# Ten padded tables, a new order of unit 0's table work, and a last unit whose layers are interleaved

## The chip, the cores and the metric

The kernel runs on one core of a Trainium2 chip. The metric is device time in microseconds (us). The engines are TensorE (PE in the profile), VectorE (DVE), ScalarE (ACT), GpSimd (POOL) and SyncE (SP); the last only issues DMAs here.

## The reference

A recommendation tower over 2048 rows: 26 embedding look-ups of width 128, the dot products of every pair among the 27 vectors (dense features and embeddings), and three layers behind them.

```python
e = jnp.stack([tbl_f[ids[:, f]] for f in range(26)], axis=1)
combined = jnp.concatenate([dense[:, None, :], e], axis=1)         # 2048 x 27 x 128
inter = jnp.einsum('bfd,bgd->bfg', combined, combined)
z = jnp.concatenate([dense, inter[:, iu0, iu1]], axis=1)           # pairs i < j: 351
h = jnp.concatenate([z, dense], axis=1)                            # 607 wide
h = jnp.maximum(h @ W_top1 + b_top1, 0.0)                          # 607 x 512
h = jnp.maximum(h @ W_top2 + b_top2, 0.0)                          # 512 x 256
y = h @ W_top3                                                     # 256 x 1
```

Ten of the tables (`HOT`: 2, 3, 6, 8, 9, 12, 22 to 25) have 1000 rows; the others have 1250 to 125000.

## The kernel before

The 2048 rows are 16 tiles of 128, worked in 8 units of two tiles (an even and an odd one). Each engine runs an order of its own, written out by hand, and semaphores join them.

Cold tables (16): POOL gathers rows with indirect DMAs (L299), one for each tile and table, 256 in all, paced by `keep_pace`. PE turns them in five runs a tile (`turn(t, r)`, L351) into the one PSUM bank `t_ps`, and ACT copies them to `xT` (`copy_cold`, L679). In unit 0 the last run of tile 1 holds gathers 29 to 31 of the unit, counted from 0.

Hot tables (10): each is loaded once as 125 partitions of 8 rows (4 KB a partition) into `stage` (SP, L252). ACT rounds it to `hot_high` (`table_part`, L657), and DVE subtracts to get the rest, `hot_low`, in place of `stage` (`cut_table`, L521). For each unit and table PE spreads the indices over the partitions, two tables at a time (`spread_indices`, L326, into `s_ps`), DVE compares them with the row numbers `row_of` to a one-hot of 8 x 256 columns (`one_hot`, L517, two buffers), and PE multiplies low and high parts by it, 16 matmuls of 256 columns (`look_up(u, h)`, L339, into `l_ps`). ACT copies each pair of tables to `xT` (`copy_hot`, L669). In unit 0, look-up h needs table h cut.

A one-hot for table h waits for look-up h - 2 (two buffers) and, for even h, for the spread of its pair; a spread waits for both one-hots of the pair before. `stage` shares its place with `hot_low`.

SP issues in this order: the indices, the hot indices, tables 0 and 1, two dense tiles, tables 2 to 9, a small array, then dense tile 2; the weights wait for look-up 8 of unit 0.

Products: `gram(t, c)` (L369), four chunks of 16 matmuls a tile, copied out by ACT (L690) and DVE (L534) to `zg`. `pack` on DVE (L541, L546) transposes and compacts them to `zc`, PE turns that (`turn_z`, L377), ACT rounds it (`copy_z`, L699) and DVE cuts it (`cut_z`, L554).

Layers: `layer(u, i)` with i = 0 to 3 is the first layer in four parts of 128 outputs (12 matmuls: three chunks of pairs and one of dense features, each in three products of high and low parts, L381 to L383), i = 4, 5 the second in two parts (12 matmuls each), i = 6 is y (8 small matmuls, L424). ACT applies bias and relu, twice for the first layer (`h1_high`, L716, and `h1`, L717), and DVE cuts the rest (`cut_h`, L566). All layers use the one bank `h_ps`, except the first layer of the last unit, which uses the two banks of `g_ps`. The layers of a unit are placed between the look-ups of the next two units, so that PE has other work while ACT and DVE finish them. Behind unit 7 nothing follows; the order there, on PE, is layers 4, 5 and 6 of unit 6, then `last_first_layer` (dense chunks, turn of z of tile 15, the 36 other matmuls of the first layer), then layers 4, 5 and 6 of unit 7.

Of the kernel before, what the change touches and what calls it, by code (L numbers as in the profile page):

```python
# [5 lines left out]
F32 = mybir.dt.float32  # L6
# [10 lines left out]
HOT_TABLE = 1000  # L17
HOT_ROWS = 8
HOT_P = HOT_TABLE // HOT_ROWS
# [32 lines left out]
def dlrm_tower(nc, dense, ids, hot_ids, tables, w_pairs, w_dense, w_dense2, w2, small, y):  # L52
# [8 lines left out]
    HOT_PAIRS = NH // 2  # L61
# [31 lines left out]
    with ExitStack() as ctx:  # L93
# [14 lines left out]
        row_of = sb("row_of", [HOT_P, HOT_ROWS])  # L108
# [4 lines left out]
        with nc.sbuf_tensor("stage", [HOT_P, NH, HOT_ROWS * D], F32) as stage:  # L113
            pass
        hot_low = sb("hot_low", [HOT_P, NH, HOT_ROWS * D], F32R)
        hot_high = sb("hot_high", [HOT_P, NH, HOT_ROWS * D], F32R)
        with nc.sbuf_tensor("ones", [P, P], F32) as ones:
            pass
        onehot = [sb(f"onehot{i}", [HOT_P, HOT_ROWS, UNIT], F32R) for i in range(ONEHOTS)]
# [114 lines left out]
        def _(sp):  # L234
# [33 lines left out]
        def _(pool):  # L268
# [5 lines left out]
                      allow_small_or_imprecise_dtypes=True).then_inc(rows_numbered, 1)  # L274

# [29 lines left out]
        def _(pe):  # L305
# [85 lines left out]

            def layer(u, i):
                out = hidden_place(u, i)
# [9 lines left out]
                elif u < UNITS - 1 or i > M1:  # L403
# [6 lines left out]
                elif i < M1 + M2:  # L410
                    cols = slice(P * (i - M1), P * (i - M1 + 1))
# [3 lines left out]
                    for k in range(M1):  # L415
                        last = in_parts(out, w2_high[:, k, cols], w2_low[:, k, cols], h1_high[:, k, :],
                                        h1_low[:, k, :], k == 0, k == M1 - 1)
# [10 lines left out]
            def last_first_layer():  # L428

                u = UNITS - 1  # L430
# [7 lines left out]
                for i in range(M1):  # L438
                    for q in range(PQ):
                        last = hidden_chunk(u, i, q, False, q == PQ - 1)  # L440
                    last.then_inc(h_done, 1)
# [4 lines left out]
            for u in range(UNITS):  # L446
# [53 lines left out]
            for i in range(M1, LAYERS):  # L500
                layer(UNITS - 2, i)
            last_first_layer()
            for i in range(M1, LAYERS):
                layer(UNITS - 1, i)

        @block.vector
        def _(dve):
            def one_hot(u, h):
                n = NH * u + h
                if h % 2 == 0:  # L510
                    dve.wait_ge(spread, HOT_PAIRS * u + h // 2 + 1)
# [3 lines left out]
                here = s_ps[0:HOT_P, h % 2, :].unsqueeze(1).to_broadcast([HOT_P, HOT_ROWS, UNIT])  # L515
                rows = row_of[:].unsqueeze(2).to_broadcast([HOT_P, HOT_ROWS, UNIT])
# [60 lines left out]
            one_hot(0, 0)  # L577
            dve.memset(zc[:, PAIR_ROWS:], 0.0)
            for a in range(2):
# [267 lines left out]
```

## Time and profile before

| | us |
|---|---|
| median of 3 runs | 436.4 (435.78 to 436.57) |
| the profiled execution | 437.08, its span 435.3 |
| PE busy | 397.5 (91% of the span), 3344 matmuls |
| VectorE busy | 298.8 (69%) |
| ScalarE busy | 189.8 (44%) |
| GpSimd busy | 246.8 (57%) |

The page cuts the span in 40 slices of 10.9 us. PE is at 9 tenths or more in nearly all of them after the seventh, and at 5 to 8 tenths in the first six; the DMA share is 4 to 7 tenths in the first five and 1 to 2 from then on. PE's granted clock is full except in slices four to six. The rows on which the prediction rests come in numbered groups below; a row of a timeline gives start, duration, engine, line, operation, tiles, shapes and count, and in brackets how long the engine sat idle before it and for whom.

### The profile page before, as it was taken

Reading aid. Unit: us, or ns where it says so; the run is one execution under the profiler, and the core shown is the slowest. Engines: PE = TensorE matmul, PEld = TensorE weight load, DVE = VectorE, ACT = ScalarE, POOL = GpSimd, SP = SyncE. Lnnn points to the kernel's source line nnn. Section 1 sums busy time; section 2 is a strip of 40 time slices with the busy share of each in tenths; the row PEclk is TensorE's granted clock in tenths of the full one; section 3 lists DMA queues with packets and bytes.
Section 4 is the critical chain, followed back from the end, with each engine's and each line's share of the span. In section 5 each row is a group of like instructions: output and inputs, shape, how many; then the busy total and the mean of one; then the engine's idle time right before and its main releaser. Section 6 shows DMA issues by size and latency. Waiting matters only on the chain.

```text
span 435.3 us, 8172 instructions
## 1 busy us (share of the span) xinstructions
PE 397.5 (91%) x3344; PEld 388.6 (89%) x3344; DVE 298.8 (69%) x290; ACT 189.8 (44%) x411; POOL 246.8 (57%) x263
## 2 busy tenths in 40 slices
PE   0667589889999999999999999999999999999975
PEld 0656489889999999999999999999999999999974
DVE  5786664998678756978578756877487847872631
ACT  2234336344643355324643365334634365345622
POOL 5364746566656565666666566656666665663000
PEclk9996779999999999999999999999999999999999
DMA  5444731111111111111111111211121111111000
GB/s 131 140 157 146 225 90 50 50 44 54 44 50 50 44 48 44 50 50 49 50 50 44 44 49 44 56 44 49 44 56 47 45 44 44 50 42 32 2 2 1
DMA packets 13616, 25.58 MB, mean 59 GB/s; under 512 B 4846, under 2 KB 7614, under 8 KB 13580
## 3 DMA queue, kind: packets, MB, share of 16 engines
q0 software_dynamic: 8192, 16.79, 14.9%
q1 hardware_dynamic: 5292, 8.27, 5.9%
q8 instruction: 27, 0.44, 0.4%
q14 instruction: 9, 0.07, 0.1%
q10 hardware_dynamic: 96, 0.00, 0.0%
HBM read 25.04 MB, written 0.01 MB: 58 GB/s over the span
## 4 chain that ended last, share of the span: by engine, by line
PE 84%; DMA 6%; SPq 6%; DVE 2%; ACT 1%; issue 1%; DVEq 0%
PE l_ps L339 31%; PE g_ps L369 25%; PE t_ps L351 6%; DMA stage<-in_tbl 6%; SPq L252 5%; PE h_ps L381 5%; PE h_ps L382 5%; PE h_ps L383 5%; PE s_ps L326 2%; PE h_ps L424 2%; PE t_ps L377 1%; DVE onehot L517 1%; PE g_ps L381 1%; DVE zf L541 0%; ACT h L721 0%
## 5 line engine op out<-in xcount | busy, mean ns | idle before, releaser
L299 POOL DMA_INDIRECT emb<-in_tbl,idx x256 | 246.0, 961 | 149.6 <-issue 55.7
L517 DVE TENSOR_TENSOR onehot<-s_ps,row_of 125x2048 fp32r<-125x2048 f32 x80 | 180.6, 2286 | 25.0 <-PE s_ps L326 22.0
L369 PE MATMUL g_ps<-xT 128*123 128x108 f32 x1024 | 116.6, 271 | 0.0
L369 PEld LDWEIGHTS g_ps<-xT 128*123 128x123 f32 x1024 | 113.8, 188 | 0.3 <-ACT xT L669 0.2
L339 PE MATMUL l_ps<-onehot,hot_low 125*128 125x256 f32 x640 | 97.6, 296 | 14.6 <-DVE hot_low L521 7.0
L339 PEld LDWEIGHTS l_ps<-onehot,hot_low 125*128 125x128 f32 x640 | 84.1, 196 | 17.6 <-DVE hot_low L521 8.4
L339 PE MATMUL l_ps<-onehot,hot_high 125*128 125x256 f32 x640 | 93.3, 291 | 0.0
L339 PEld LDWEIGHTS l_ps<-onehot,hot_high 125*128 125x128 f32 x640 | 86.0, 199 | 0.0
L690 ACT COPY zg<-g_ps 27x216 f32<-27x216 f32 x160 | 52.6, 329 | 46.5 <-PE g_ps L369 45.3
L669 ACT COPY xT<-l_ps 128x512 f32<-128x512 f32 x40 | 31.9, 797 | 92.8 <-PE l_ps L339 92.8
L534 DVE COPY zg<-g_ps 27x216 f32<-27x216 f32 x96 | 36.9, 384 | 41.1 <-PE g_ps L369 40.2
L679 ACT COPY xT<-t_ps 128x384 f32<-128x384 f32 (+1 forms) x80 | 48.4, 605 | 17.9 <-PE t_ps L351 17.3
L351 PE MATMUL t_ps<-ident,emb 128*128 128x128 f32 x272 | 44.3, 279 | 2.3 <-issue 1.3
L351 PEld LDWEIGHTS t_ps<-ident,emb 128*128 128x128 f32 x272 | 33.0, 147 | 2.7 <-issue 1.4
L566 DVE TENSOR_TENSOR h_low<-h,h_high 128x256 fp32r<-128x256 f32 x32 | 13.6, 425 | 29.8 <-ACT h L717 29.5
L381 PE MATMUL h_ps<-z_high,wz_low 128*128 128x256 f32 (+1 forms) x112 | 33.9, 303 | 0.0
L541 DVE STREAM_TRANSPOSE zf<-zg 128x864 f32<-128x864 f32 x16 | 30.6, 1910 | 1.9 <-DVE zg L534 0.5
L382 PE MATMUL h_ps<-z_low,wz_high 128*128 128x256 f32 (+1 forms) x112 | 31.6, 282 | 0.0
L383 PE MATMUL h_ps<-z_high,wz_high 128*128 128x256 f32 (+1 forms) x112 | 31.5, 282 | 0.0
L326 PE MATMUL s_ps<-hot_idx,ident 80*128 80x256 f16 x80 | 16.4, 287 | 13.2 <-DVE onehot L517 9.3
L657 ACT CAST hot_high<-stage 125x1024 fp32r<-125x1024 f32 x10 | 10.5, 1046 | 32.0 <-DMA stage<-in_tbl 32.0
L381 PEld LDWEIGHTS h_ps<-z_high,wz_low 128*128 128x128 f32 (+1 forms) x112 | 21.2, 190 | 1.0 <-issue 1.0
(49 smaller groups left out, 287.7 us busy)
## 6 DMA issues: line engine op xcount, KB each, us to landing
stage<-in_tbl SPq DMA_DIRECT2D x10, 500.0 KB
emb<-in_tbl,idx POOLq DMA_INDIRECT x256, 2.5
emb<-in_r_dense_features SPq DMA_DIRECT2D x16, 64.0 KB, 2.0
wz<-in_W_pairs SPq DMA_DIRECT2D x1, 512.0 KB
w2s<-in_W_top SPq DMA_DIRECT2D x1, 512.0 KB, 10.4
wz<-in_W_dense SPq DMA_DIRECT2D x1, 256.0 KB
wd<-in_W_dense SPq DMA_DIRECT2D x1, 256.0 KB
wz<-in_W_pairs SPq DMA_DIRECT2D x1, 216.0 KB
```

Source lines behind the costliest of these rows:

```text
L299: pool.indirect_dma_start(emb[:, t % 2, place, :], None, tables[f][:, :], bass.IndirectOffsetOnAxis(ap=idx[:, t, f:f + 1], axis=0)).then_i ...
L339: last = pe.matmul(l_ps[:, h % 2, :], part[:, h, P * k:P * (k + 1)], onehot[(NH * u + h) % ONEHOTS][:, k, :], start=(part is hot_low and k ...
L351: last = pe.transpose(bank[:, n, :], emb[:, t % 2, place, :], ident[:])
L369: last = pe.matmul(g_ps[c % 2][0:TALL, i, 0:WIDE], four.rearrange("d s f -> d (s f)")[:, 0:TALL], four[:, :, 0:FEATS], start=True, stop=True)
L381: pe.matmul(out, w_low, x_high, start=start, stop=False)
L382: pe.matmul(out, w_high, x_low, start=False, stop=False)
L383: return pe.matmul(out, w_high, x_high, start=False, stop=stop)
L517: dve.tensor_tensor(onehot[n % ONEHOTS][:], here, rows, ALU.is_equal).then_inc(onehot_ready, 1)
L534: last = dve.tensor_copy(*gram_out(t, j, c))
L669: act.copy(xT[:, :, :, place:place + 2], l_ps[:].rearrange("d h (a s) -> d a s h", a=2)).then_inc(hot_out, 1)
L679: act.copy(xT[:, t % 2, :, places[0]:places[-1] + 1], t_ps[:, 0:len(places), :].rearrange("d f s -> d s f")).then_inc(emptied, 1)
L690: last = act.copy(*gram_out(t, j, c))
```

## The change

Four things are done.

1. The ten hot tables are padded on the host from 1000 to 1024 rows and stacked into one array, so a table is 128 partitions of 8 rows. `stage`, `hot_low`, `hot_high`, `row_of` and the one-hots have 128 partitions in place of 125.
2. Unit 0's work on tables is reordered. DVE makes both one-hots of the first pair before any subtraction, then cuts tables 0 to 2, and cuts table h + 1 after one-hot h (before: table h). ACT rounds tables 0 to 3 ahead of its first copy (before: 0 and 1), and each later table two steps sooner. The two memsets of `xT`'s padding go from DVE to POOL, ahead of its gathers.
3. In units 2 to 7, `turn(even, 1)` and its ACT copy stand ahead of layer 4 of the unit two back (before: behind it).
4. The end is woven: the second layer of unit 7 takes each part of the first as soon as it is cut, in `l_ps` and `s_ps`, and unit 6's layers 5 and 6 stand between.

```diff
-HOT_TABLE = 1000
-HOT_P = HOT_TABLE // HOT_ROWS
...
+    laid["hot_tables"] = _np.stack([
+        _np.pad(laid[f"tbl_{f}"], ((0, P * HOT_ROWS - laid[f"tbl_{f}"].shape[0]), (0, 0))) for f in HOT])
...
-            for h, f in enumerate(HOT):
-                sp.dma_start(stage[:, h, :], tables[f].rearrange("(p k) d -> p (k d)", k=HOT_ROWS)
+            for h in range(NH):
+                sp.dma_start(stage[:, h, :], hot_tables[h].rearrange("(p k) d -> p (k d)", k=HOT_ROWS)
...
         def hidden_place(u, i):
-            if u == UNITS - 1 and i < M1:
+            if u < UNITS - 1:
+                return h_ps[:, 0:UNIT]
+            if i < M1:
                 return g_ps[i // 2][:, 4 * (i % 2):4 * (i % 2) + 2, :].rearrange("m a s -> m (a s)")
-            return h_ps[:, 0:UNIT]
+            return (l_ps, s_ps)[i - M1][:, 0, :]
...
@@ gpsimd, ahead of the gathers
+            for a in range(2):
+                last = pool.memset(xT[:, a, :, FEATS:ROWS], 0.0)
+            last.then_inc(pads_zero, 1)
...
@@ tensor
+            def second_chunk(u, i, k, start, stop):
+                cols = slice(P * i, P * (i + 1))
+                return in_parts(hidden_place(u, M1 + i), w2_high[:, k, cols], w2_low[:, k, cols], h1_high[:, k, :],
+                                h1_low[:, k, :], start, stop)
...
                     pe.wait_ge(h_ready, (LAYERS - 1) * (u + 1))
+                    pe.wait_ge(y_copied, u)
...
+            def last_first_part(i):
+                for q in range(PQ):
+                    last = hidden_chunk(UNITS - 1, i, q, False, q == PQ - 1)
+                last.then_inc(h_done, 1)
+
+            def last_second_part(k):
+                pe.wait_ge(h_cut, M1 * (UNITS - 1) + k + 1)
+                for i in range(M2):
+                    last = second_chunk(UNITS - 1, i, k, k == 0, k == M1 - 1)
+                    if k == M1 - 1:
+                        last.then_inc(h_done, 1)
+
+            def last_layers():
+                layer(UNITS - 2, M1)
                 pe.wait_ge(out_act, CHUNKS * TILES)
                 pe.wait_ge(out_dve, dve_chunks(TILES - 1, CHUNKS - 1))
                 pe.wait_ge(dense_cut, UNITS)
                 for i in range(M1):
-                    hidden_chunk(u, i, PQ, True, False)
+                    hidden_chunk(UNITS - 1, i, PQ, True, False)
                 turn_z(TILES - 1)
+                layer(UNITS - 2, M1 + 1)
                 pe.wait_ge(z_cut, TILES)
+                last_first_part(0)
+                last_first_part(1)
+                last_second_part(0)
+                last_first_part(2)
+                last_second_part(1)
+                last_first_part(3)
+                last_second_part(2)
+                layer(UNITS - 2, M1 + M2)
+                last_second_part(3)
+                layer(UNITS - 1, M1 + M2)
...
                 look_up(u, 1)
+                turn(even, 1)
                 if u >= 2:
                     layer(u - 2, M1)
-                turn(even, 1)
...
@@ vector, ahead of the loop over units
             one_hot(0, 0)
+            one_hot(0, 1)
             dve.memset(zc[:, PAIR_ROWS:], 0.0)
-            for a in range(2):
-                last = dve.memset(xT[:, a, :, FEATS:ROWS], 0.0)
-            last.then_inc(pads_zero, 1)
-            cut_table(0)
-            one_hot(0, 1)
-            cut_table(1)
+            for h in range(3):
+                cut_table(h)
...
@@ scalar
-            table_part(0)
-            table_part(1)
+            for h in range(4):
+                table_part(h)
...
@@ scalar, the end
+            layer(UNITS - 2, M1)
+            copy_z(TILES - 1)
+            layer(UNITS - 2, M1 + 1)
+            for i in range(M1):
+                layer(UNITS - 1, i)
+            layer(UNITS - 2, M1 + M2)
             for i in range(M1, LAYERS):
-                layer(UNITS - 2, i)
-            copy_z(TILES - 1)
-            for i in range(LAYERS):
                 layer(UNITS - 1, i)
```

## Rows read from the trace of the kernel before

**Rows 1.** Windows: stretch, length, busy us of each engine, clock, DMA share, GB/s

```profile
0.00:60.00 60.00, 33.86 (x195) 30.22 (x196) 40.97 (x29) 17.94 (x22) 33.56 (x38) 0.86 0.51 157
...
85.00:405.00 320.00, 318.65 (x2770) 315.15 (x2769) 231.94 (x225) 147.83 (x328) 197.10 (x209) 1.00 0.18 46
```

**Rows 2.** The chain in order of time: start, duration, what

```profile
26.78 25.98 DMA stage<-in_tbl
...
55.14 3.78 PE l_ps L339 x16
...
124.66 1.93 PE l_ps L339 x16
```

**Rows 3.** Timeline of ScalarE: the first table's rounding

```profile
9.28 1.04 ACT L657 CAST hot_high<-stage 125x1024 fp32r<-125x1024 f32 x1 [7.18 <-DMA stage<-in_tbl]
```

**Rows 4.** Windows of 3.4 us in unit 0, the columns of Rows 1

```profile
29.50:32.90 3.40, 2.22 (x17) 2.05 (x18) 3.27 (x2) 0.86 (x2) 1.58 (x2) 1.00 0.49 164
32.90:36.30 3.40, 1.49 (x11) 1.21 (x12) 2.44 (x2) 1.54 (x2) 2.60 (x3) 1.00 0.40 142
36.30:39.70 3.40, 2.32 (x12) 1.91 (x10) 2.25 (x3) 1.55 (x2) 1.99 (x3) 0.51 0.47 160
...
49.90:53.30 3.40, 2.44 (x13) 1.86 (x11) 1.17 (x1) 0.52 (x1) 1.89 (x2) 0.52 1.05 258
```

**Rows 5.** Timeline of VectorE, 0 to 90 us

```profile
4.66 2.29 DVE L517 TENSOR_TENSOR onehot<-s_ps,row_of 125x2048 fp32r<-125x2048 f32 x1 [0.78 <-PE s_ps L326]
...
7.06 1.27 DVE L580 MEMSET xT<- 128x640 f32 x2
...
17.97 2.29 DVE L517 TENSOR_TENSOR onehot<-s_ps,row_of 125x2048 fp32r<-125x2048 f32 x1 [1.11 <-PE l_ps L339]
20.33 1.23 DVE L521 TENSOR_TENSOR hot_low<-stage,hot_high 125x1024 fp32r<-125x1024 f32 x1
21.47 2.28 DVE L517 TENSOR_TENSOR onehot<-s_ps,row_of 125x2048 fp32r<-125x2048 f32 x1
...
80.90 4.49 DVE L517 TENSOR_TENSOR onehot<-s_ps,row_of 125x2048 fp32r<-125x2048 f32 x2
```

**Rows 6.** Timeline of TensorE, unit 0

```profile
14.10 2.06 PE L339 MATMUL l_ps<-onehot,hot_low 125*128 125x256 f32 x8
...
58.72 1.05 PE L351 MATMUL t_ps<-ident,emb 128*128 128x128 f32 x4
59.61 2.27 PE L369 MATMUL g_ps<-xT 128*123 128x108 f32 x16
```

**Rows 7.** Timeline of GpSimd, 0 to 90 us

```profile
3.65 1.24 POOL L299 DMA_INDIRECT emb<-in_tbl,idx  x1 [2.18 <-DMA idx<-in_ids]
...
19.39 0.94 POOL L299 DMA_INDIRECT emb<-in_tbl,idx  x1 [0.30 <-issue]
20.63 1.74 POOL L299 DMA_INDIRECT emb<-in_tbl,idx  x1 [0.30 <-issue]
```

**Rows 8.** Timeline of TensorE, 412 to 435 us

```profile
412.52 0.36 PE L381 MATMUL h_ps<-h_high,w_low 128*128 128x256 f32 x1
...
419.45 0.49 PE L377 MATMUL t_ps<-ident,zc 128*128 128x128 f32 x3
421.10 0.39 PE L381 MATMUL g_ps<-z_high,wz_low 128*128 128x256 f32 x1 [1.16 <-DVE z_low L554]
...
425.39 0.28 PE L383 MATMUL g_ps<-z_high,wz_high 108*128 108x256 f32 x1
427.06 0.39 PE L381 MATMUL h_ps<-h_high,w_low 128*128 128x256 f32 x1 [1.39 <-DVE h_low L566]
...
431.63 1.02 PE L424 MATMUL h_ps<-small_s,h 128*128 128x1 f32 x8 [0.66 <-ACT h L721]
```

**Rows 9.** Timeline of VectorE, 415 to 416 us

```profile
415.62 0.35 DVE L546 COPY zc<-zf 128x364 f32<-128x364 f32 x1
```

**Rows 10.** The page's DMA issues: tiles, queue, kind, count, KB each, us to landing

```profile
emb<-in_r_dense_features SPq DMA_DIRECT2D x16, 64.0 KB, 2.0
```

More of the change, by code:

```diff
@@ L49, in pair_rows, with dlrm_tower @@
     return out
-def dlrm_tower(nc, dense, ids, hot_ids, tables, w_pairs, w_dense, w_dense2, w2, small, y):
+def dlrm_tower(nc, dense, ids, hot_ids, hot_tables, tables, w_pairs, w_dense, w_dense2, w2, small, y):
     B, D = dense.shape
@@ L60, in dlrm_tower @@
     LAYERS = M1 + M2 + 1
-    HOT_PAIRS = NH // 2
+    PAIRS = NH // 2
     assert D == P
@@ L107, in dlrm_tower @@
         ident16 = sb("ident16", [P, P], F16)
-        row_of = sb("row_of", [HOT_P, HOT_ROWS])
+        row_of = sb("row_of", [P, HOT_ROWS])
         emb = sb("emb", [P, 2, NC + 1, D])
         xT = sb("xT", [P, 2, P, ROWS])
-        with nc.sbuf_tensor("stage", [HOT_P, NH, HOT_ROWS * D], F32) as stage:
+        with nc.sbuf_tensor("stage", [P, NH, HOT_ROWS * D], F32) as stage:
             pass
-        hot_low = sb("hot_low", [HOT_P, NH, HOT_ROWS * D], F32R)
-        hot_high = sb("hot_high", [HOT_P, NH, HOT_ROWS * D], F32R)
+        hot_low = sb("hot_low", [P, NH, HOT_ROWS * D], F32R)
+        hot_high = sb("hot_high", [P, NH, HOT_ROWS * D], F32R)
         with nc.sbuf_tensor("ones", [P, P], F32) as ones:
             pass
-        onehot = [sb(f"onehot{i}", [HOT_P, HOT_ROWS, UNIT], F32R) for i in range(ONEHOTS)]
+        onehot = [sb(f"onehot{i}", [P, HOT_ROWS, UNIT], F32R) for i in range(ONEHOTS)]
         zg = [sb(f"zg{a}", [P, FEATS, ROWS]) for a in range(2)]
@@ L415, in layer @@
                     for k in range(M1):
-                        last = in_parts(out, w2_high[:, k, cols], w2_low[:, k, cols], h1_high[:, k, :],
-                                        h1_low[:, k, :], k == 0, k == M1 - 1)
+                        last = second_chunk(u, i - M1, k, k == 0, k == M1 - 1)
                     last.then_inc(h_done, 1)
@@ L499, in _ @@
                 gram(odd, 3)
-            for i in range(M1, LAYERS):
-                layer(UNITS - 2, i)
-            last_first_layer()
-            for i in range(M1, LAYERS):
-                layer(UNITS - 1, i)
+            last_layers()
         @block.vector
@@ L510, in one_hot @@
                 if h % 2 == 0:
-                    dve.wait_ge(spread, HOT_PAIRS * u + h // 2 + 1)
+                    dve.wait_ge(spread, PAIRS * u + h // 2 + 1)
                 if n >= ONEHOTS:
                     dve.wait_ge(looked_up, n - ONEHOTS + 1)
-                here = s_ps[0:HOT_P, h % 2, :].unsqueeze(1).to_broadcast([HOT_P, HOT_ROWS, UNIT])
-                rows = row_of[:].unsqueeze(2).to_broadcast([HOT_P, HOT_ROWS, UNIT])
+                here = s_ps[0:P, h % 2, :].unsqueeze(1).to_broadcast([P, HOT_ROWS, UNIT])
+                rows = row_of[:].unsqueeze(2).to_broadcast([P, HOT_ROWS, UNIT])
                 dve.tensor_tensor(onehot[n % ONEHOTS][:], here, rows, ALU.is_equal).then_inc(onehot_ready, 1)
@@ L602, in _ @@
                 else:
-                    cut_table(4)
+                    cut_table(5)
                 one_hot(u, 5)
                 if u == 0:
-                    cut_table(5)
+                    cut_table(6)
                 if u == 1:
@@ L741, in _ @@
                     weight_part(1)
+                copy_cold(even, 1)
                 if u >= 2:
                     layer(u - 2, M1)
-                copy_cold(even, 1)
                 if u:
@@ L831 @@
     laid["W_pairs"] = pairs[_np.array(rows)]
+    laid["hot_tables"] = _np.stack([
+        _np.pad(laid[f"tbl_{f}"], ((0, P * HOT_ROWS - laid[f"tbl_{f}"].shape[0]), (0, 0))) for f in HOT])
+    for f in HOT:
+        del laid[f"tbl_{f}"]
     laid["W_dense"] = w1[0:D]
@@ L842 @@
     y = nc.dram_tensor("out_y", (B, 1), _mybir.dt.float32, kind="ExternalOutput").ap()
-    dlrm_tower(nc, aps["r_dense_features"], aps["ids"], aps["hot_ids"], [aps[f"tbl_{f}"] for f in range(NF)],
+    dlrm_tower(nc, aps["r_dense_features"], aps["ids"], aps["hot_ids"], aps["hot_tables"],
+               [aps.get(f"tbl_{f}") for f in range(NF)],
                aps["W_pairs"], aps["W_dense"], aps["W_dense2"], aps["W_top2"], aps["small"], y)
```

45 lines of the change are left out of this document (15 added, 30 removed).

## The prediction

> **What bounds the kernel now.** I read the windows by stage first [rows 1]. From 85 to 405 us TensorE (PE) is busy 318.65 of 320 us: there it is the bound, and an edit helps only if it takes work from PE. In the first 60 us it is busy 33.86, so 26 us of idle time are to be had there if their cause goes. Then the chain in order of time [rows 2]: up to 52.76 us (26.78 + 25.98) it is the table transfers; after that come a rounding on ScalarE (ACT), a subtraction on VectorE (DVE) and, at 55.14, the last look-up on PE. So unit 0 runs at the pace at which ten tables arrive: the rounding of table 0 starts at 9.28 [rows 3], table 9 lands at 52.76, one every 4.83 us (43.5 / 9). Why so slow is in the windows of [rows 4]: from 29.5 to 32.9 us the 16 DMA engines are busy 0.49 and move 164 GB/s, though SP has tables queued; from 49.9 to 53.3, with the weights (128 partitions) in flight, the share is 1.05 at 258 GB/s. In the steady stretch, gathers alone take 0.18 [rows 1], so the tables take about 0.49 - 0.18 = 0.31 of the engines, which is 5 of 16. A table has 125 partitions, and 5 is the largest number up to 16 that divides 125. The Trainium skill (DMA: Bandwidth & Descriptors, "Why a DMA increments its semaphore by 16 and not by 1") has this as its rule: a DMA issued by SP is split over the largest number of engines up to 16 that divides the outermost size of both sides. By that rule, the trace agrees, with its 0.31.
> The tail after 412.5 us is one serial string: PE stops for each ACT or DVE step between two layers. Its rows stand at edit 4.
>
> **Edit 1: tables padded to 128 partitions.** A table now moves 524 instead of 512 KB, but over all 16 engines. The window at a share of 1.05 moved 258 GB/s with gathers; less the steady 46 GB/s [rows 1, 4] that leaves 212, or 2.5 us a table. Bounds: 3.2 us (524 KB at the 164 GB/s of the window with tables) and 1.5 us (4.83 x 5 / 16). I take 2.5, as that window shows 128 partitions in flight. Rounding, subtraction and one-hot run over the same elements per partition and keep their times; so do the look-up matmuls (the last rival weighs that).
> What is late next? DVE has one one-hot and one subtraction for each table. A one-hot takes 2.20 us up to the next start (4.49 for two, less the 2.29 of the last), a subtraction 1.14 (20.33 to 21.47) [rows 5]. Together that is 3.34 us, more than 2.5: DVE becomes the bound of unit 0.
>
> **Edit 2: the new order in unit 0.** On DVE the two one-hots of the first pair come first, then three subtractions; ACT rounds four tables before its first copy out of PSUM. I follow DVE from its first one-hot at 4.66 [rows 5], which waits for no table:
> - The second one-hot starts at 6.86. The two memsets of `xT` (1.27 us from 7.06) have left the queue, the small one of `zc` (at most 0.2 us, 7.06 - 6.86) stays. So the first subtraction starts at 9.15, if table 0 is in by 8.1. Now its rounding starts at 9.28, on 5 engines and issued at 1.7; I take it as in time, and if it keeps its 9.28 this costs 1.2 us.
> - The first look-up starts at 9.15 + 1.23 + 0.05 = 10.43 instead of 14.10, and at half clock as before: from 14.10 to the DVE start at 17.97 that it released are 3.87 us [rows 5, 6]. So the third one-hot starts at 14.3. Tables 1 and 2 are cut under that cover.
> - One-hots 2 to 9 start every 3.34 us: the last at 14.3 + 7 x 3.34 = 37.7, done at 40.0.
> - PE then spreads the next indices (0.4 us at most) and does look-up 9 in 1.93 us at full clock [rows 2]: the first turn of tile 1 starts at 42.3 instead of 58.72 [rows 6].
> Gain in the head: 16.4 us. A table is needed every 3.34 us, so even 3.2 us would be hidden. SP's later issues move up too: the weights' wait for look-up 8 ends near 35 us, and they are in long before unit 1 wants them.
> The memsets moved to GpSimd (POOL) stand ahead of its gathers. POOL sits idle for 2.18 us before the first of them, waiting for the indices [rows 7], and the pair took DVE 1.27: I take zero. Were POOL three times slower, seven gathers would start some 1.6 us late; the eighth waits for the first look-up (14.3) in any case, so that too is hidden.
>
> **Edit 3: turn(even, 1) ahead of the layer in units 2 to 7, on PE and ACT.** PE has 1.35 us of idle time in 320 to recover [rows 1]. What the turn needs, an ACT copy, is done while look-up 1 runs (1.93 us), so it should not wait either. I take zero; bounds -0.2 and, with a late copy in each of six units, +0.3 x 6 = 1.8 us.
>
> **Edit 4: the last unit's layers.** Matmuls of 256 columns run every 0.12 us: 36 of them from 421.10 to 425.39 + 0.12 [rows 8]. The new order:
> - 412.52: 24 matmuls (layer 4 of unit 6, then the dense part, which no longer stands behind y) end at 415.4.
> - The turn of z needs the packed z, ready at 415.62 + 0.35 [rows 9]. It starts at 416.05 instead of 419.45, and 3 + 12 matmuls (layer 5 of unit 6) carry PE to 417.8. That covers the cut of z, due 421.10 - 419.45 = 1.65 us after the turn's start, at 417.7.
> - Parts 0 and 1 of the first layer, 18 matmuls, to 420.0. A part's cut reaches PE 427.06 - 425.51 = 1.55 us after the part's end (two ACT steps, one DVE step), so second part 0 starts at 420.45: 0.45 us idle remain.
> - 6, 9, 6, 9 and 6 matmuls: 424.8; y of unit 6, 1.0 us: 425.8; the last 6: 426.5. The cuts of parts 1 to 3 come at 421.5, 423.85 and 425.7, all covered.
> - ACT on the last half and the step to y take 0.82 us (0.66 idle [rows 8] and 0.16 of pipeline): y starts at 427.3 instead of 431.63.
> Gain in the tail: 4.3 us. Bounds: 3.3, if ACT comes 0.5 us late at two of these seams, and 4.75, if the 0.45 goes as well. PE's new wait for `y_copied` ahead of the last y holds nothing: that ACT copy follows the y of unit 6 and is done by 426.1.
>
> **The sum.** The profiled execution took 437.08 us with a span of 435.3 and lies 0.7 us above the median of 436.4. It would take 437.08 - 16.4 - 4.3 = 416.4, and the median becomes 436.4 - 20.7 = 415.7.
>
> **Rivals.**
> - The clock falls in unit 0 as it does now. It reads 1.00 in a window in which PE is busy 2.22 of 3.40 us and in the next with 1.49; then it reads 0.51 [rows 4]. PE has, in each new step of 3.34 us, a look-up (1.93) and about 0.4 of turns and spreads: 2.3 us, like the window after which it held. That is close enough to leave it open. A pair of look-ups at half clock takes 2 x 3.8 [rows 2] + 1.4 = 9 us on PE against 6.7 on DVE, +2.3 for each fall, and +1.9 if it catches the last look-up: 418 to 422. The Trainium skill (TensorE: Matmul & The Clock Gate, "Why this matters for your kernels") asks for no idle gap above about 3 us; by that advice no fall comes after 14.3, and the time stays at the forecast.
> - POOL becomes the bound. Its gathers start 1.25 us apart, and one that met a subtraction took 1.74 instead of 0.94 [rows 7]. From 14.3, 25 gathers end at 45.5; with seven such meetings at 51.1. Given 2.0 us from issue to landing [rows 10], the last turn of tile 1, due near 51.3 (9 us after its first, as now), is 1 to 2 us late: 417.2. Beside it, the Trainium skill (SBUF — State Buffer, "SBUF: two separate sides") has GpSimd and a DVE operation with two SBUF inputs exclude one another. By that rule the three subtractions in a row hold only gathers that are not needed before 17 us.
> - It does not do what it says: the transfers are held by HBM or their 4 KB rows, not by 5 of 16 engines. Then table 9 still lands at 52.8 and only the tail is gained: 436.4 - 4.3 = 432.1. The 258 GB/s window speaks against it.
> - Slower: a look-up matmul costs more with all 128 rows, in eight units, most of them with nothing to hide it. From 20.7 us / 1,280 matmuls = 16 ns each it eats the gain; at 20 ns the kernel takes 441. For it speaks only that no row shows a 128-row look-up. Against it: 16 matmuls with 125 rows take 1.93 us, 0.12 each [rows 2], and those with 128 in the tail the same 0.12 [rows 8].
>
> **How the numbers follow.** Forecast as summed, 413.8 to 418: 0.70. A clock that falls, 418 to 422: 0.13. POOL or a late first table, 417 to 419: 0.08. No wider transfers, 432: 0.05. Slower, 441: 0.02. Something unseen: 0.02. The low end is the forecast less 0.45 in the tail, less 0.4 for the first products behind look-up 9 (an estimate: their 2.27 us [rows 6] lie partly at half clock now), less 1.0 if the clock rises earlier than it does now: 413.8. The high end takes in two falls, or one that catches the last look-up: 420.5. About 0.2% (0.9 us) is what a measurement of this kernel can tell from no change. Faster 0.96, same 0.01, slower 0.03.
>
> **What would show it.** Right: the roundings of tables start every 2 to 3 us and end by 30 us, with a DMA share near 1; DVE has no gap from 14 to 40 us; the first turn of tile 1 starts near 42 us; the steady look-ups still take 1.93 us; the last y starts 14.8 us after the tail's first layer matmul, against 431.63 - 412.52 = 19.1 now. Wrong: roundings still 4.8 us apart (third rival), matmuls at half pace between 20 and 42 us (first), PE waiting for gathers at the last turn of tile 1 (second), look-ups above 1.93 us in the steady units (fourth).

## The result, and the profile after

The changed kernel takes 417.97 us at the median of 9 runs, the kernel before 435.85 in the runs beside it: a ratio of 0.9591, 95% interval 0.9577 to 0.9606. That is 17.9 us less, where 20.7 were forecast; the forecast was 415.7, its range 413.8 to 420.5. The profiled execution took 419.28 us with a span of 417.2. One of the nine runs took 651.03 us at a granted clock of 0.563, a slow state that some runs of the kernel before show too, and the ratio here and below is that of the fast runs alone.

The page of the changed kernel:

```profile
PE 391.9 (94%) x3344; PEld 384.4 (92%) x3344; DVE 297.3 (71%) x288; ACT 188.9 (45%) x411; POOL 250.1 (60%) x265
...
PEclk9999998999999999999999999999999999999998
DMA  7915322111121111112121211111111111111000
GB/s 244 374 41 169 106 52 58 46 50 46 50 54 38 49 48 50 46 41 57 39 57 39 59 43 46 50 41 51 46 52 52 43 47 42 52 42 40 2 0 2
...
PE 86%; DVE 9%; issue 2%; DMA 1%; POOL 1%; ACT 1%; SPq 0%; DVEq 0%; POOLq 0%
```

The table loads now fill the first two slices (10.4 us each), at 244 and 374 GB/s; before, no slice ahead of the weights went above 157. On the chain, the 6% of table transfers are gone and DVE has 9%, so DVE took their place as the bound of unit 0. Its timeline, with the line numbers of the changed kernel (one_hot is L541, cut_table L545):

```profile
4.71 4.49 DVE L541 TENSOR_TENSOR onehot<-s_ps,row_of 128x2048 fp32r<-128x2048 f32 x2 [0.78 <-PE s_ps L329]
9.14 1.20 DVE L545 TENSOR_TENSOR hot_low<-stage,hot_high 128x1024 fp32r<-128x1024 f32 x1
...
14.30 2.29 DVE L541 TENSOR_TENSOR onehot<-s_ps,row_of 128x2048 fp32r<-128x2048 f32 x1 [1.47 <-PE l_ps L342]
16.51 1.22 DVE L545 TENSOR_TENSOR hot_low<-stage,hot_high 128x1024 fp32r<-128x1024 f32 x1
17.65 2.28 DVE L541 TENSOR_TENSOR onehot<-s_ps,row_of 128x2048 fp32r<-128x2048 f32 x1
...
37.65 2.28 DVE L541 TENSOR_TENSOR onehot<-s_ps,row_of 128x2048 fp32r<-128x2048 f32 x1
```

Behind the row at 14.30 none up to 37.65 has an idle time in brackets, and the one-hots stand 3.34 us apart (23.35 / 7). The shape of the instructions is now 128 partitions, their durations are those of [rows 5]. ScalarE's roundings (L676) show when the tables land:

```profile
6.63 1.04 ACT L676 CAST hot_high<-stage 128x1024 fp32r<-128x1024 f32 x1 [4.53 <-DMA stage<-in_hot_tables]
8.21 1.04 ACT L676 CAST hot_high<-stage 128x1024 fp32r<-128x1024 f32 x1 [0.53 <-DMA stage<-in_hot_tables]
10.53 1.04 ACT L676 CAST hot_high<-stage 128x1024 fp32r<-128x1024 f32 x1 [1.27 <-DMA stage<-in_hot_tables]
12.27 1.05 ACT L676 CAST hot_high<-stage 128x1024 fp32r<-128x1024 f32 x1 [0.69 <-DMA stage<-in_hot_tables]
```

One table in 1.9 us (5.64 / 3). The later roundings stand behind other work of ACT and wait for no table. TensorE (look_up is L342, the turn L354):

```profile
10.45 2.05 PE L342 MATMUL l_ps<-onehot,hot_low 128*128 128x256 f32 x8 [0.58 <-issue]
...
42.13 0.60 PE L354 MATMUL t_ps<-ident,emb 128*128 128x128 f32 x4
...
49.06 0.52 PE L354 MATMUL t_ps<-ident,emb 128*128 128x128 f32 x3 [1.42 <-DMA emb<-in_tbl,idx]
...
52.75 0.52 PE L354 MATMUL t_ps<-ident,emb 128*128 128x128 f32 x3 [1.47 <-DMA emb<-in_tbl,idx]
...
61.94 1.20 PE L342 MATMUL l_ps<-onehot,hot_low 128*128 128x256 f32 x8
...
68.65 1.89 PE L342 MATMUL l_ps<-onehot,hot_low 128*128 128x256 f32 x8 [1.87 <-DVE onehot L541]
```

The first turn of tile 1 starts at 42.13, 16.6 us sooner than in [rows 6]. But PE then waits twice, 2.89 us in all, for gathers. GpSimd's timeline says why:

```profile
14.47 0.94 POOL L302 DMA_INDIRECT emb<-in_tbl,idx  x1 [2.06 <-PE l_ps L342]
...
18.85 0.95 POOL L302 DMA_INDIRECT emb<-in_tbl,idx  x1 [0.30 <-issue]
20.10 1.77 POOL L302 DMA_INDIRECT emb<-in_tbl,idx  x1 [0.30 <-issue]
...
23.43 1.77 POOL L302 DMA_INDIRECT emb<-in_tbl,idx  x1 [0.30 <-issue]
```

From gather 7 at 14.47 on, each gather starts 0.30 us behind the end of the one before, so nothing else holds GpSimd. From 16.96 to 36.77 every other gather is long, 1.77 us: the one that starts while DVE is in a subtraction (19.85, 23.18 and so on, each 1.2 us long). There are seven such, the first of them 1.59 us long.

The tail on PE:

```profile
398.31 0.36 PE L384 MATMUL h_ps<-h_high,w_low 128*128 128x256 f32 x1
...
401.93 0.52 PE L380 MATMUL t_ps<-ident,zc 128*128 128x128 f32 x3 [0.55 <-DVE zc L570]
...
406.34 0.39 PE L384 MATMUL l_ps<-h_high,w_low 128*128 128x256 f32 x1 [0.31 <-DVE h_low L590]
...
413.16 1.45 PE L431 MATMUL h_ps<-small_s,h 128*128 128x1 f32 x8 [0.62 <-ACT h L740]
```

Three waits are left of what was a serial string: 0.55, 0.31 and 0.62 us. The last y starts 14.85 us after the tail's first matmul (19.11 before, [rows 8]), though it takes 1.45 us itself where it took 1.02.

Where the 17.9 us come from can be followed by the lead over the kernel before: 16.6 us at the first turn of tile 1; 14.9 at look-up 0 of unit 1, 13.3 at look-up 3, 14.2 at the tail's first matmul, 18.5 at the last y and 18.1 in the span. Two rows of the kernel before for this:

```profile
76.87 1.19 PE L339 MATMUL l_ps<-onehot,hot_low 125*128 125x256 f32 x8
...
85.93 1.20 PE L339 MATMUL l_ps<-onehot,hot_low 125*128 125x256 f32 x8
```

### The profile page after: what moved, and what is told of

Read it like the earlier page. It is cut to its first block, busy times and chain, and to the rows that moved or that the text cites. A ratio compares the mean times of both kernels' runs of the same rounds, so it can differ in the third digit from the quotient of the medians.

```text
span 417.2 us, 8171 instructions
## 1 busy us (share of the span) xinstructions
PE 391.9 (94%) x3344; PEld 384.4 (92%) x3344; DVE 297.3 (71%) x288; ACT 188.9 (45%) x411; POOL 250.1 (60%) x265
## 4 chain that ended last, share of the span: by engine, by line
PE 86%; DVE 9%; issue 2%; DMA 1%; POOL 1%; ACT 1%; SPq 0%; DVEq 0%; POOLq 0%
PE l_ps L342 33%; PE g_ps L372 26%; PE t_ps L354 6%; DVE onehot L541 5%; PE h_ps L384 5%; PE h_ps L385 5%; PE h_ps L386 5%; PE s_ps L329 2%; DVE hot_low L545 2%; PE h_ps L431 2%; PE t_ps L380 1%; DVE zf L565 1%; POOL emb L302 1%; DMA emb<-in_tbl,idx 1%; DMA hot_raw<-in_hot_ids 1%
## 5 line engine op out<-in xcount | busy, mean ns | idle before, releaser
L541 DVE TENSOR_TENSOR onehot<-s_ps,row_of 128x2048 fp32r<-128x2048 f32 x80 | 180.4, 2285 | 25.0 <-PE s_ps L329 23.3
L342 PE MATMUL l_ps<-onehot,hot_low 128*128 128x256 f32 x640 | 95.7, 293 | 5.1 <-DVE onehot L541 2.7
L342 PE MATMUL l_ps<-onehot,hot_high 128*128 128x256 f32 x640 | 91.2, 286 | 0.0
L342 PEld LDWEIGHTS l_ps<-onehot,hot_low 128*128 128x128 f32 x640 | 82.8, 193 | 7.0 <-ACT xT L688 3.5
L342 PEld LDWEIGHTS l_ps<-onehot,hot_high 128*128 128x128 f32 x640 | 84.1, 195 | 0.0
L354 PE MATMUL t_ps<-ident,emb 128*128 128x128 f32 x272 | 43.1, 274 | 3.5 <-DMA emb<-in_tbl,idx 2.9
L354 PEld LDWEIGHTS t_ps<-ident,emb 128*128 128x128 f32 x272 | 32.0, 144 | 4.1 <-issue 2.4
L385 PEld LDWEIGHTS h_ps<-z_low,wz_high 128*128 128x128 f32 (+1 forms) x112 | 21.4, 191 | 0.0
```

The source lines that it names most:

```text
L342: last = pe.matmul(l_ps[:, h % 2, :], part[:, h, P * k:P * (k + 1)], onehot[(NH * u + h) % ONEHOTS][:, k, :], start=(part is hot_low and k ...
L354: last = pe.transpose(bank[:, n, :], emb[:, t % 2, place, :], ident[:])
L385: pe.matmul(out, w_high, x_low, start=False, stop=False)
L541: dve.tensor_tensor(onehot[n % ONEHOTS][:], here, rows, ALU.is_equal).then_inc(onehot_ready, 1)
```

## The experiments

**e1: the padding alone.** The kernel before with edit 1 and nothing else. Beside the stack on the host and `HOT_P = P`, this is the line:

```diff
-                sp.dma_start(stage[:, h, :], tables[f].rearrange("(p k) d -> p (k d)", k=HOT_ROWS)
+                sp.dma_start(stage[:, h, :], hot_tables[h].rearrange("(p k) d -> p (k d)", k=HOT_ROWS)
```

> The kernel before with its ten hot tables padded to 128 partitions in one array; no order changed. Theory (a table moves over 5 of 16 DMA engines before, over all 16 after): the tables land within some 12 us, DVE becomes the bound of unit 0, the first look-up starts near 12.0 us (14.10 before; the memsets and the second one-hot still stand ahead of or between the subtractions), the first turn of tile 1 near 44.8. From there the gathers decide as in the changed kernel, 1.6 us later than there. With the old tail that gives 418.0 + 1.6 + 4.3 = 424 us. Rival (the transfers are bound by HBM or by their 4 KB rows, and the order did it): roundings stay 4.8 us apart, 435 us or so.

424.56 us, ratio 0.974 (0.9703 to 0.9778), as expected. PE's timeline has the first look-up at 11.93 (12.0 expected) and the first turn of tile 1 at 44.63 (44.8 expected):

```profile
11.93 2.06 PE L338 MATMUL l_ps<-onehot,hot_low 128*128 128x256 f32 x8
...
44.63 0.60 PE L350 MATMUL t_ps<-ident,emb 128*128 128x128 f32 x4
...
51.30 0.52 PE L350 MATMUL t_ps<-ident,emb 128*128 128x128 f32 x3 [1.17 <-DMA emb<-in_tbl,idx]
```

So the padding alone brings 11.5 us (436.05 - 424.56) of the 17.9, and the wait for gathers is there already: it comes with DVE's pace, not with the new order.

**e2: the new order without the wide transfers.** The changed kernel, with every table loaded by two DMAs:

```diff
-                sp.dma_start(stage[:, h, :], hot_tables[h].rearrange("(p k) d -> p (k d)", k=HOT_ROWS)
-                             ).then_inc(table_landed[h], 16)
+                rows = hot_tables[h].rearrange("(p k) d -> p (k d)", k=HOT_ROWS)
+                sp.dma_start(stage[0:125, h, :], rows[0:125, :]).then_inc(table_landed[h], 16)
+                sp.dma_start(stage[125:P, h, :], rows[125:P, :]).then_inc(table_landed[h], 16)
...
-                act.wait_ge(table_landed[h], 16)
+                act.wait_ge(table_landed[h], 32)
```

> The changed kernel, but each table of 128 partitions is loaded by two DMAs, of 125 and of 3 partitions; all else is the same. Theory (the number of partitions of a DMA sets how many engines carry it, 5 for 125): the roundings are 4.8 us apart again, the last table lands near 52 us, and the time is 418 + 13 = 431 us (15 us later at the first turn of tile 1, less the 2 to 3 us of gather waits that this hides). Rival (the one contiguous array or the padded size made the loads fast): within 1 us of 418.

435.5 us, ratio 0.9977 (0.9956 to 0.9998). The roundings start 4.9 us apart again (9.32 to 53.74 in 9 steps): the mechanism stands. But the kernel is 4.5 us slower than expected, and the first turn of tile 1 starts at 62.05, 3.3 us later than in [rows 6]. ScalarE's timeline shows what is queued behind table 3, and PE's who waits for it:

```profile
24.53 1.04 ACT L677 CAST hot_high<-stage 128x1024 fp32r<-128x1024 f32 x1 [3.88 <-DMA stage<-in_hot_tables]
25.48 0.58 ACT L699 COPY xT<-t_ps 128x512 f32<-128x512 f32 x1
```

```profile
26.11 0.90 PE L355 MATMUL t_ps<-ident,emb 128*128 128x128 f32 x3 [6.85 <-ACT xT L699]
```

ACT rounds four tables before its first copy out of PSUM. With a table each 1.9 us that costs nothing; with one each 4.9 us the copy stands until 25.48 and PE behind it until 26.11. The same happens again at table 8, and this is the wait from which the late end of unit 0 follows: ACT rounds that table, which lands at 48.7, ahead of a copy that PE has needed since 45.2:

```profile
50.30 2.08 PE L343 MATMUL l_ps<-onehot,hot_low 128*128 128x256 f32 x8 [5.11 <-ACT xT L689]
```

The woven tail, worth 4.1 us by e3 below, is in this kernel too, and yet it gains only 0.6 us on the kernel before (436.05 - 435.5): with slow loads the new order of unit 0 costs some 3.6 us (an estimate, 4.1 - 0.55). Edit 2 pays only on top of edit 1.

**e3: the tail of the kernel before.** The changed kernel, the last unit as it was, on PE (ACT's order likewise):

```diff
-                layer(UNITS - 2, M1)
+                for i in range(M1, LAYERS):
+                    layer(UNITS - 2, i)
...
-                layer(UNITS - 2, M1 + 1)
                 pe.wait_ge(z_cut, TILES)
-                last_first_part(0)
-                last_first_part(1)
-                last_second_part(0)
...
-                last_second_part(3)
-                layer(UNITS - 1, M1 + M2)
+                for i in range(M1):
+                    last_first_part(i)
+                for i in range(M1, LAYERS):
+                    layer(UNITS - 1, i)
```

> The changed kernel with the order of the end of before, on PE and ACT. Theory: the woven tail is worth 4.3 us from the tail's first layer matmul to the last y, of which the changed kernel's profile gives back 0.4 in a slower last y: 418.0 + 3.9 to 4.3 = 422.1. Rival (the tail's gain is smaller, since the last y runs at half clock only in the woven tail): 421.

422.11 us, ratio 0.9681 (0.9645 to 0.9717). The last y on PE, 19.08 us after that kernel's first layer matmul of the tail at 397.46:

```profile
416.54 1.02 PE L431 MATMUL h_ps<-small_s,h 128*128 128x1 f32 x8 [0.61 <-ACT h L734]
```

The tail is worth 4.1 us (422.11 - 417.97; 4.3 forecast). So the three parts are padding 11.5, order on top of it 2.45 (424.56 - 422.11, with edit 3, which e10 finds to be worth nothing), tail 4.1.

**e4: gathers no longer paced in unit 0.** They were made to wait for look-ups; here they go as fast as GpSimd can:

```diff
-                if u == 0:
-                    if m >= 7:
-                        pool.wait_ge(looked_up, 2 * (m - 7) // 5 + 1)
-                elif m % 2 == 0:
+                if u and m % 2 == 0:
```

> The changed kernel without the waits on look-ups that pace the gathers of unit 0 (gather 7 and later). Theory (in the changed kernel the gathers are the bound between unit 0's look-ups and the products of tile 0: PE waits 1.42 and 1.47 us for them): gather 7 starts at 12.4 instead of 14.5, the two waits shrink from 2.9 to 0.9 us, 416.0 us. Rival one (these waits come from slow landing, not from GpSimd's start times): 418, the waits stay. Rival two (freed gathers collide with the table loads): tables land later, but they have room, so no more than 0.5 us.

416.64 us, ratio 0.9546 (0.9512 to 0.9581). GpSimd's gather 7 starts 1.78 us sooner, and PE has one wait of 0.58 where it had two of 2.89:

```profile
12.69 1.16 POOL L299 DMA_INDIRECT emb<-in_tbl,idx  x1 [0.30 <-issue]
```

```profile
51.52 0.52 PE L351 MATMUL t_ps<-ident,emb 128*128 128x128 f32 x3 [0.58 <-DMA emb<-in_tbl,idx]
```

The gathers that meet a subtraction still take 1.77 to 1.87 us. A start 1.8 us sooner gains 1.3 us in the time, where 2 were expected (416.0). The two waits for gathers shrank as expected (2.89 to 0.58 us, 0.9 forecast); but PE's old wait of 1.05 us for an ACT copy is back at the first of these turns (48.69), and the expectation had not counted it.

**e5: a subtraction with one SBUF input.** To take the holds away and keep the pacing, the changed kernel's cut subtracts zeros in PSUM instead of `hot_high`. `hot_low` then holds the whole table instead of its lower part, that is, the split of the table is left out; each instruction's size stays (the zeros are set by one more memset on DVE, not shown):

```diff
-                dve.tensor_tensor(hot_low[:, h, :], stage[:, h, :], hot_high[:, h, :].bitcast(F32),
-                                  ALU.subtract).then_inc(table_cut, 1)
+                dve.tensor_tensor(hot_low[:, h, :].rearrange("p (a b) -> p a b", b=UNIT),
+                                  stage[:, h, :].rearrange("p (a b) -> p a b", b=UNIT),
+                                  h_ps[:, 0:UNIT].unsqueeze(1).to_broadcast([P, 4, UNIT]),
+                                  ALU.subtract).then_inc(table_cut, 1)
```

> The changed kernel, with cut_table subtracting zeros out of PSUM in place of the rounded table in SBUF: it reads one operand from SBUF where it read two, over the same elements. hot_low then holds the whole table, so part of the computation is left out (the split of the hot tables into high and low). Theory (a gather that meets a subtraction waits until it ends, since both want the same way into SBUF; seven such meetings of 0.83 us make the gathers late): in unit 0 every gather takes 0.94 us from gather 7 on, the two waits of 2.9 us at the turns of tile 1 go, 416.0 to 416.6 us. Rival (the gathers are slow because each is longer while DVE is busy at all, or because of DMA traffic): gathers of 1.77 us stay and 418 us.

415.48 us, ratio 0.9535 (0.9518 to 0.9552). DVE's subtraction is as long as before, and the gather beside it on GpSimd is short:

```profile
19.68 1.21 DVE L546 TENSOR_TENSOR hot_low<-stage,h_ps 128x1024 fp32r<-128x1024 f32 x1
```

```profile
20.54 0.94 POOL L303 DMA_INDIRECT emb<-in_tbl,idx  x1 [0.30 <-issue]
```

Both waits of PE for gathers are gone. The holds come from the second SBUF input of the subtraction, not from DVE being busy, and they are worth 2.5 us (417.97 - 415.48), somewhat more than the 1.4 to 2.0 expected.

**e6: 120 and 8 partitions.** As e2, the cut at 120 instead of 125. **e7: 124 and 4 partitions.** These ask whether the number of partitions sets the number of engines, or any narrow DMA is slow.

> The changed kernel, each table loaded by two DMAs of 120 and of 8 partitions. Theory (engines = the largest number up to 16 that divides the partitions: 15 and 8): tables land nearly as fast as in the changed kernel, the roundings follow each other by 2 to 2.5 us, 418 to 419 us. Rival (anything but full 128 partitions is slow): 430 us or more, as with 125 and 3.

> The changed kernel, each table loaded by two DMAs of 124 and of 4 partitions. Theory (4 engines for each of the two): one partition fewer than 125 makes it slower: 4.9 us x 5 / 4 = 6.1 us between roundings, table 9 near 64 us, 435.5 + 11 = 446 us. Rival (the rate follows the number of partitions, or odd numbers are slow): roundings 4.9 us apart or faster, 436 us or less.

e6: 419.3 us, ratio 0.9611 (0.9583 to 0.9639), roundings 3.05 us apart as long as each waits for its table (6.80 to 25.10 in 6 steps), where 2 to 2.5 were expected. Two of its four runs took 420.1 and 420.6 us at a mean granted clock of 0.991 and 0.989, the other two 417.8 and 418.5 at 0.998 and 0.999, so most of the 1.3 us over the changed kernel is a clock that falls in some runs. e7: 445.21 us (one execution; 446 expected), roundings 5.7 us apart (6.1 expected). ScalarE's first and last rounding in e7:

```profile
12.38 1.04 ACT L677 CAST hot_high<-stage 128x1024 fp32r<-128x1024 f32 x1 [10.28 <-DMA stage<-in_hot_tables]
...
63.92 1.05 ACT L677 CAST hot_high<-stage 128x1024 fp32r<-128x1024 f32 x1 [4.42 <-DMA stage<-in_hot_tables]
```

So 128, 120 + 8, 125 + 3 and 124 + 4 partitions give a table every 1.9, 3.0, 4.9 and 5.7 us. The largest numbers up to 16 that divide 128, 120, 125 and 124 are 16, 15, 5 and 4: the order is that of the divisors. With 124 + 4 a table is slower than with 125 + 3, so neither the bytes nor the number of partitions in the first DMA explains it. The small second DMA doesn't either: the kernel before had none, and a table every 4.83 us. The shares of the 16 DMA engines tell more. From 10 to 30 us in e6, e2 and e7, and from 10 to 15 us in the changed kernel (the last three columns are granted clock, DMA share and GB/s):

```profile
10.00:30.00 20.00, 15.01 (x84) 14.06 (x85) 14.10 (x10) 9.12 (x12) 13.80 (x11) 0.83 0.99 223
10.00:30.00 20.00, 7.64 (x39) 6.71 (x39) 9.30 (x6) 4.99 (x7) 7.66 (x7) 0.82 0.43 141
10.00:30.00 20.00, 6.99 (x36) 6.17 (x36) 5.88 (x4) 3.13 (x3) 7.38 (x7) 0.92 0.33 116
10.00:15.00 5.00, 4.55 (x24) 4.59 (x25) 3.40 (x4) 2.35 (x3) 2.60 (x3) 1.00 1.03 392
```

With the same seven gathers on GpSimd in e2 and e7, the share falls from 0.43 to 0.33, and more than half of the engines' time is idle in both. In e6 they are nearly always busy, as in the changed kernel, and yet move 223 GB/s instead of 392. So its 3.0 us a table do not come from a missing engine; what makes the 120 + 8 split slower than 128 stays open.

**e8: e4 with a one-hot sooner.** In unit 1 PE waits for DVE ahead of look-up 2; here DVE makes that one-hot ahead of packing z:

```diff
+                if u == 1:
+                    one_hot(u, 2)
                 if u:
                     pack(even - 1)
-                one_hot(u, 2)
+                if u != 1:
+                    one_hot(u, 2)
```

> The kernel of e4_free_pace with one more edit: in unit 1 VectorE makes one-hot 2 ahead of the packing of tile 1. In e4 PE waits 1.84 us for that one-hot and its clock falls behind the wait (look-up 2 of unit 1 takes 3.4 us against 1.9). Theory: that wait goes, part of it comes back 2 us later at one-hot 3, and the clock stays at 2.4 GHz: 416.6 - 1 to 3 = 414.6. Rival (VectorE is the bound of unit 1's start whatever its order): the wait moves as a whole, 416.6.

416.83 us, ratio 0.9567 (0.955 to 0.9584), against 416.64 without it. The expected 414.6 did not come. The wait has moved by one look-up, as the rival had it:

```profile
65.89 1.22 PE L339 MATMUL l_ps<-onehot,hot_low 128*128 128x256 f32 x8 [0.42 <-ACT xT L688]
...
69.70 0.39 PE L326 MATMUL s_ps<-hot_idx,ident 80*128 80x256 f16 x2 [1.63 <-DVE onehot L538]
```

DVE has the same work before the same look-ups; its order decides only where PE waits for it.

**e9: the one-SBUF-input cut, exact.** ACT writes each rounded table a second time, into two PSUM banks of `g_ps` that are free in unit 0, and DVE subtracts from there:

```diff
-                act.copy(hot_high[:, h, :], stage[:, h, :]).then_inc(table_high, 1)
+                act.copy(hot_high[:, h, :], stage[:, h, :]).then_inc(rounded, 1)
+                act.wait_ge(rounded, h + 1)
+                if h >= 2:
+                    act.wait_ge(table_cut, h - 1)
+                act.copy(high_ps(h), hot_high[:, h, :].bitcast(F32)).then_inc(table_high, 1)
...
-                dve.tensor_tensor(hot_low[:, h, :], stage[:, h, :], hot_high[:, h, :].bitcast(F32),
+                dve.tensor_tensor(hot_low[:, h, :], stage[:, h, :], high_ps(h),
```

> The changed kernel, exact in what it computes: ScalarE writes the rounded table a second time, into the product banks that are free in unit 0, and VectorE subtracts from there, so it reads one operand from SBUF. Theory (e5: that frees the gathers): gathers of 0.94 us, no wait at the turns of tile 1, VectorE's pitch still 3.34; ScalarE has 1 us more a table, hidden in its 3 to 5 us waits: 415.5 to 416.0, 2 us under the changed kernel. Rival (ScalarE comes late with a copy that a look-up waits for, as its queue now also waits for subtractions): up to 418.

415.64 us, ratio 0.9535 (0.9522 to 0.9548): 2.3 us faster than the changed kernel. ACT has 10.2 us more to do in unit 0 and waits for cuts. DVE's third cut waits 1.17 us for it (12.55), which is hidden, since the one-hot behind that cut waits for the first look-up anyway. The gathers are as in e5:

```profile
27.70 1.02 ACT L684 COPY g_ps<-hot_high 128x1024 f32<-128x1024 f32 x1 [0.71 <-DVE hot_low L549]
```

```profile
24.39 0.94 POOL L306 DMA_INDIRECT emb<-in_tbl,idx  x1 [0.30 <-issue]
```

**e10: edit 3 undone.** The changed kernel, the turn behind the layer in units 2 to 7, on PE and ACT:

```diff
-                turn(even, 1)
                 if u >= 2:
                     layer(u - 2, M1)
+                turn(even, 1)
```

> The changed kernel with turn(even, 1) and its copy behind the layer again, as before, in units 2 to 7. Theory (PE has no idle time there): within 0.3 us of the changed kernel's 417.7. Rival (the move took small waits out of each unit): 1 us or more slower, 0.2 per unit.

417.71 us, ratio 0.9587 (0.9573 to 0.9601): the same as the changed kernel. Edit 3 is worth nothing that can be measured.

**e11: the memsets back on DVE,** behind the small one of `zc`:

```diff
-            for a in range(2):
-                last = pool.memset(xT[:, a, :, FEATS:ROWS], 0.0)
-            last.then_inc(pads_zero, 1)
...
             dve.memset(zc[:, PAIR_ROWS:], 0.0)
+            for a in range(2):
+                last = dve.memset(xT[:, a, :, FEATS:ROWS], 0.0)
+            last.then_inc(pads_zero, 1)
```

> The changed kernel with the two memsets of xT's padding on VectorE again, between the second one-hot and the first subtraction. Theory (VectorE's queue sets the start of unit 0): the first look-up starts 1.25 us later, near 11.7, and all behind it, gather 7 too: 417.7 + 1.2 = 418.9. Rival (the gathers decide, so VectorE has slack): no difference, 417.7.

419.3 us, ratio 0.9627 (0.9609 to 0.9644): 1.3 us slower. DVE's memsets push its three cuts, and with them the first look-up (11.70), by 1.2 us:

```profile
9.26 1.27 DVE L602 MEMSET xT<- 128x640 f32 x2
10.44 3.42 DVE L542 TENSOR_TENSOR hot_low<-stage,hot_high 128x1024 fp32r<-128x1024 f32 x3
```

So the move alone is worth its duration, as edit 2 had it, and costs nothing on GpSimd.

## Why the prediction was right, and where it was wrong

**The cause of the slow loads: right.** By the divisor of the partition count, 5 engines became 16; e2 and e7 bear it out by their pitch and by their share of the engines, e6 in the order only. The Trainium skill (DMA: Bandwidth & Descriptors, "Why a DMA increments its semaphore by 16 and not by 1") orders the four pitches rightly; it gives e6 15 engines, near the share of 0.99 there, but that alone would leave e6's pitch near the 1.9 us of the changed kernel (2.0, an estimate: 1.9 x 16 / 15), and 3.0 was measured. A table lands every 1.9 us where 2.5 was taken, inside the bounds of 1.5 and 3.2; nothing hung on it, since 3.34 is the pace of DVE. Table 0's rounding starts at 6.63, in time for the 8.1 that was needed. The forecast had taken that as given, at a price of 1.2 us if not. The third rival (transfers not widened) falls.

**What is late next: right.** DVE's pitch is 3.34 us, as forecast, the first look-up is at 10.45 (10.43) and at half clock, as forecast (2.05 us for its first 8 matmuls), the third one-hot at 14.30 (14.3), the first turn of tile 1 at 42.13 (42.3). The gain of the head up to there is 16.6 us (16.4).

**The memsets on GpSimd and edit 3 at zero: right,** by e11 and e10.

**The tail: right.** 14.85 us from the first layer matmul to the last y (14.8), 4.1 us in the time by e3 (4.3).

**The gathers: the step that failed.** Edit 2 followed DVE to 42.3 and took the rest of unit 0 as unchanged, so gathers were costed at nothing, and the rival "POOL becomes the bound" shared a chance of 0.08 with a late first table. It happened: PE waits 1.42 and 1.47 us for gathers at the turns of tile 1. One wait of 1.05 us for an ACT copy that e9 still has is hidden behind them, so the lead falls from 16.6 to 14.9 (76.87 - 61.94). The rival had the mechanism right (25 gathers from 14.3 us on, seven meetings of 0.8 us each) and gave 417.2, which lies 1.5 above the forecast; by e9 the holds are worth 2.3 us. What misled was the reading of [rows 7]: there a gather that took 1.74 us cost nothing, since a later one waited for a look-up anyway, as this row of the kernel before shows:

```profile
33.09 0.94 POOL L299 DMA_INDIRECT emb<-in_tbl,idx  x1 [1.71 <-PE l_ps L339]
```

With look-ups 3.34 us apart, that slack is gone, and each hold adds to GpSimd's queue. All terms of the rival stood in the text; it deserved to be in the sum. The Trainium skill's rule that a GpSimd operation which reads SBUF and a DVE operation with two SBUF inputs exclude one another (SBUF — State Buffer, "SBUF: two separate sides") agrees with e5 and e9, where the second input in PSUM makes every gather of unit 0 behind the first 0.94 or 0.95 us; the prediction used it only for the three subtractions in a row, and not for the seven behind 14.3 us.

With the holds gone, e9 takes 415.64 and e5 415.48, gains of 20.3 and 20.4 us on 435.89 and 435.88, where 20.7 were forecast. So the gathers account for 2.3 of the missing 2.8 us (2.0 to 2.4 if e9 is set against the runs of the changed kernel in which the clock did not fall, 417.6 to 418.0). Of the last 0.5 us no run shows the cause. In the traces no term falls short: the spans of before and e9 are 21.8 us apart (435.3 and 413.5). One reading is that the terms were taken from an execution of 437.08 us, 1.2 above the 435.85 measured beside the changed kernel; that is argued only.

That the time lies in the range is in part luck. 417.97 is at the very top of the 413.8 to 418 that had a chance of 0.70, with 2.3 us in it that the sum put at nothing, and the room above, up to 420.5, had been made for falls of the clock.

**The clock: the first rival named the wrong place.** In unit 0 of the changed kernel the granted clock is 1.00 up to 60 us, and no look-up behind the first one is at half clock, so the rival's price (418 to 422) was not due. The clock fell in unit 1 of the profiled execution. The windows there, columns us, busy time of PE, PEld, DVE, ACT and POOL (with counts), granted clock, DMA share and GB/s:

```profile
64.00:67.00 3.00, 2.78 (x24) 2.54 (x22) 2.93 (x3) 1.04 (x2) 2.39 (x3) 1.00 0.35 87
67.00:70.00 3.00, 1.35 (x7) 1.38 (x8) 3.00 (x2) 1.54 (x4) 2.14 (x3) 0.81 0.16 49
70.00:73.00 3.00, 3.00 (x19) 2.85 (x19) 2.32 (x4) 0.09 (x1) 0.94 (x1) 0.63 0.17 44
```

Behind PE's wait of 1.87 us at 68.65 the look-up runs at half clock (1.89 us for its first 8 matmuls, 1.20 else). The lead falls from 14.9 to 13.3 us; 0.6 comes back at the turn behind look-up 3, where PE sits idle for 0.66 us (75.43) instead of 1.26 (89.36 in the kernel before). Over the runs of the changed kernel, four with a mean granted clock of 0.992 or 0.993, the profiled one among them, took 418.8 to 419.3 us, six with 0.997 or more 417.6 to 418.0. If the four all had this fall, it costs 1.2 us. e3 has a wait of 1.80 us at the same look-up (68.73) and less work on PE in the same window, and no fall there:

```profile
67.00:70.00 3.00, 1.27 (x11) 1.30 (x12) 3.00 (x2) 1.69 (x4) 2.23 (x3) 1.00 0.19 51
```

What decides between the two stays open, and so does whether the fall can be kept away. The Trainium skill (TensorE: Matmul & The Clock Gate, "Why this matters for your kernels") wants gaps kept below about 3 us; the fall came behind a wait of 1.87 us, so here the measurement decides, and a shorter gap is no safeguard.

**The fourth rival fell:** look-ups on 128 rows take 1.20 and 1.12 us for 8 matmuls each, overlapping, as those on 125 did in [rows 2].

## What to carry to other kernels

Read the share of the DMA engines in a stretch with a known load, and take off what the other transfers need: the 0.31 that was left told that 125 partitions use five of 16, and padding to 128 was worth 11.5 us. When a bound goes, take the next pitch (here 3.34 us) and lay it against every queue that the old bound had kept waiting: a step that was late for free is late at a price. And where one engine's operation holds another's again and again, moving one of its operands may end it, at the price of a copy on an engine with time to spare: in e9 ten copies of 1.02 us on ACT for 2.3 us of the kernel.

## What the runs showed of the hardware that was not expected

- A table loaded as 124 + 4 partitions arrives every 5.7 us, as 125 + 3 every 4.9. As 120 + 8 it takes 3.0 against 1.9 as 128, with the engines' share at 0.99 and 1.03, and 223 against 392 GB/s.
- An indirect DMA issued by GpSimd takes 0.94 us, and 1.77 where it starts within a DVE subtraction with two SBUF inputs; with the second input in PSUM 0.95. Not every overlap costs that much: beside the first three subtractions of the changed kernel (9.14 to 12.83) the gathers at 10.04 and 11.47 took 1.12 and 0.94 us, while in e11 the two beside such a row of three (from 10.21 and 12.72) took 2.21 and 1.97. What decides between these stays open.
- DVE pays too: its cast of `ident` took 0.23 us in the kernel before and 1.49 beside GpSimd's memsets in the changed one, hidden behind the indices. In e11, with the memsets on DVE, it is 0.23 again.
- The clock fell behind a wait of 1.87 us in the changed kernel's profiled execution and behind one of 1.84 in that of e4; behind waits of 1.66 to 1.80 at the same look-up (e3, e5, e9, e10, e11) it did not. The mean clocks of the other runs of the changed kernel say that it doesn't fall in each of them.
- The last y takes 1.45 us instead of 1.02 in the profiled execution of the changed kernel, at a granted clock of 0.57 from 413 to 417 us; in e10, of the same tail, 1.02. The waits ahead of it are 0.62 us in both; what decides stays open.
